# Second products of the gated layer moved to Pool, row maxima taken in four pieces, and all orders drawn up anew

**Profile.** The page is one execution under the profiler, slowest core; times in us unless marked ns, Lnnn a source line. Parts: engine busy times, 40 slices in busy tenths (PEclk is TensorE's granted clock), DMA queues, the critical chain, the costliest instruction groups (busy, mean ns, idle before and its releaser), DMA issues.

```text
span 172.2 us, 4856 instructions; the slowest of 8 cores (170.5 to 172.2 us)
## 1 busy us (share of the span) xinstructions
PE 161.0 (94%) x1850; PEld 150.1 (87%) x1850; DVE 86.4 (50%) x275; ACT 92.4 (54%) x245; POOL 41.7 (24%) x125
## 2 busy tenths in 40 slices
PE   7499999999998889989999999999999799999992
PEld 7398999899987768878899999999999799899992
DVE  3657343347237996677864725437254462542111
ACT  2537786555898454025656564674467427534240
POOL 8302763630004630213075001140012300022000
PEclk9979999999999999999999999999999999999999
DMA  5899999999400996000000000000000000000000
GB/s 118 235 282 338 338 317 360 359 329 343 179 4 0 365 337 280 0 4 0 4 0 4 0 4 0 0 6 0 4 2 4 0 0 4 4 0 15 0 4 15
DMA packets 3654, 18.33 MB, mean 106 GB/s; under 512 B 672, under 2 KB 1840, under 8 KB 2864
## 3 DMA queue, kind: packets, MB, share of 16 engines
q1 hardware_dynamic: 3200, 17.64, 31.3%
q10 hardware_dynamic: 432, 0.38, 1.0%
HBM read 17.89 MB, written 0.13 MB: 105 GB/s over the span
## 4 chain that ended last, share of the span: by engine, by line
PE 76%; ACT 6%; DVE 5%; issue 4%; DMA 4%; POOL 3%; ACTq 1%; DVEq 0%; POOLq 0%
PE psH L1231 27%; PE psY L1231 27%; PE psS L1231 17%; DMA first<-in_first 4%; ACT hT L965 2%; PE psH L1464 2%; PE psM L1231 1%; ACT probs L914 1%; DVE xq L1020 1%; PE psS L1312 1%; ACT L965 1%; DVE m_pad L1111 1%; POOL rstd_heads L756 1%; POOL rstd_experts L756 1%; ACT L914 1%
## 5 line engine op out<-in xcount | busy, mean ns | idle before, releaser
L965 ACT ACTIVATE hT<-psH,small 128x128 f32<-128x128 f32 x128 | 36.5, 372 | 18.3 <-PE psH L1231 15.5
L1231 PE MATMUL psY<-moeA,hT 128*128 128x128 f32 x256 | 35.4, 281 | 1.2 <-DVE x L1173 0.6
L1231 PE MATMUL psH<-xnT,moeA 128*128 128x128 f32 x256 | 34.6, 277 | 0.0
L1231 PEld LDWEIGHTS psY<-moeA,hT 128*128 128x128 f32 x256 | 31.1, 191 | 3.2 <-ACT hT L965 0.9
L1231 PEld LDWEIGHTS psH<-xnT,moeA 128*128 128x128 f32 x256 | 31.4, 192 | 0.6 <-ACT xnT L853 0.2
L1173 DVE SCALAR_TENSOR_TENSOR x<-psY,comb,x 128x128 f32<-128x128 f32 x32 | 11.2, 349 | 27.9 <-PE psY L1231 24.0
L756 POOL TENSOR_TENSOR rstd_experts<-mv_experts,half 128x1 f32<-128x1 f32 x8 | 4.4, 552 | 70.0 <-DVE mv_experts L1014 70.0
L961 ACT ACTIVATE hT<-psH 128x512 f32<-128x512 f32 x16 | 9.6, 597 | 16.5 <-PE psH L1231 15.1
L1231 PE MATMUL psY<-moeB,hT 128*128 128x128 f32 x128 | 18.2, 280 | 0.0
L1231 PE MATMUL psH<-xnT,moeB 128*128 128x128 f32 x128 | 17.8, 276 | 0.0
L1231 PEld LDWEIGHTS psY<-moeB,hT 128*128 128x128 f32 x128 | 15.9, 191 | 0.7 <-issue 0.4
(11 more groups left out here) (176 smaller groups left out, 233.6 us busy)
## 6 DMA issues: line engine op xcount, KB each, us to landing
moeB<-in_moe SPq DMA_DIRECT2D x1, 4096.0 KB, 34.0
moeA<-in_moe SPq DMA_DIRECT2D x1, 4096.0 KB, 16.9
moeA<-in_moe SPq DMA_DIRECT2D x3, 1024.0 KB, 11.9
gated_w<-in_gated SPq DMA_DIRECT2D x1, 1920.0 KB, 21.7
heads<-in_heads SPq DMA_DIRECT2D x3, 516.0 KB, 15.4
moeA<-in_moe SPq DMA_DIRECT2D x2, 512.0 KB, 9.0
heads<-in_heads SPq DMA_DIRECT2D x3, 256.0 KB, 21.8
small<-in_small SPq DMA_DIRECT2D x1, 188.5 KB, 8.8
```

What stands on the lines that cost most here:

```text
L965: last = act.activation(dst[:, cols], bank[:, cols], ACT.Relu if i == 2 else ACT.Gelu, bias=b1)
L1231: return pe.matmul(o, l, r, start=start, stop=stop)
```

**Old kernel.**

| | before |
|---|---|
| time, median of 3 runs | 174.94 us (174.7 to 175.17) |
| the profiled execution's own time | 174.06 us |
| its span, slowest core | 172.2 us |
| spans of the 8 cores | 170.5 to 172.2 us |
| TensorE busy | 161.0 us (94%) |
| VectorE busy | 86.4 us (50%) |
| ScalarE busy | 92.4 us (54%) |
| Pool busy | 41.7 us (24%) |
| TensorE's share of the chain that ended last | 76% |

**Reference program.**

```python
def _L1_ffn_ref(x, Wg, We_gate, We_up, We_down, Ws_gate, Ws_up, Ws_down, Wsg):
    ...
    scores, inds = jax.lax.top_k(gates, TOP_K)
    scores = scores / jnp.sum(scores, axis=-1, keepdims=True)
    g = jnp.einsum('td,ehd->teh', xt, We_gate)
    u = jnp.einsum('td,ehd->teh', xt, We_up)
    h = jax.nn.silu(g) * u
    y_all = jnp.einsum('teh,edh->ted', h, We_down)
    ...
    shared = jax.nn.silu(xt @ Ws_gate.T) * (xt @ Ws_up.T) @ Ws_down.T
    y = y + jax.nn.sigmoid(xt @ Wsg.T) * shared

def _L1_xcond_ref(q, k, v, tau, delta, ...):        # also layers 2 and 3
    scores = jnp.einsum('blhe,bshe->bhls', qh, kh)
    scores = scores * tau[:, None, None, :] + delta[:, None, None, :]
    a = jax.nn.softmax(scale * scores, axis=-1)
    out = jnp.einsum('bhls,bshd->blhd', a, vh).reshape(B, L, D)
    return out @ Wo.T + bo
```

**Modification.** The second product of a gated step goes to Pool. Pool's operand is no longer the up part in PSUM: ScalarE copies it to a new SBUF tile `ups` of two halves, and Pool multiplies `gated_h` by it. A bank is free for step c + 2 once the first product and the copy have read it. The first product waits for the copy too. The maxima of an attention are taken in four instructions of one bank each instead of two of two. All values of `URGENCY` are replaced, so every engine's order may differ in any stage.

```diff
@@ steps(), attention
-        scored = [add("vector", "maxima", *a, n, cost=1.08, after=[mm], rank=0) for n in range(2)]
+        scored = [add("vector", "maxima", *a, n, cost=0.57, after=[mm], rank=0) for n in range(4)]
@@ steps(), gated
-            up = add("tensor", "swish", g, c, cost=0.9, after=[fc, arrive["gated"], chain["hidden"], chain["gelu"] if c < 2 else None, read.get(c - 2)], rank=5)
+            up = add("tensor", "swish", g, c, cost=0.9, after=[fc, arrive["gated"], chain["hidden"], chain["gelu"] if c < 2 else None, read.get(c - 2), taken.get(c - 2)], rank=5)
             chain["hidden"] = up
             tanh_ = add("scalar", "gates", g, c, cost=0.29, after=[up, swished.get(c - 2)], rank=2)
-            swished[c] = add("vector", "silu", g, c, cost=0.338, after=[tanh_, chain["out"]], rank=2)
-            t[c] = read[c] = add("vector", "up", g, c, cost=0.338, after=[swished[c]], rank=2)
+            copied = add("scalar", "up", g, c, cost=0.29, after=[up, t.get(c - 2)], rank=2)
+            swished[c] = add("vector", "silu", g, c, cost=0.338, after=[tanh_, copied, chain["out"]], rank=2)
+            read[c] = swished[c]
+            taken[c] = copied
+            t[c] = add("pool", "up", g, c, cost=0.73, after=[swished[c], copied], rank=2)
@@ URGENCY: every value replaced
...
@@ Pool
+            def up(g, c):
+                n = turn_c(g, c)
+                pool.wait_ge(s["up_ready"], n + 1)
+                pool.wait_ge(s["up_copied"], n + 1)
+                cols = slice(c * 2 * P, (c + 1) * 2 * P)
+                pool.tensor_tensor(gated_h[:, cols], gated_h[:, cols], ups[:, (n % 2) * 2 * P:(n % 2 + 1) * 2 * P], ALU.mult).then_inc(s["hidden_ready"], 1)
@@ ScalarE
+            def up(g, c):
+                n = turn_c(g, c)
+                act.wait_ge(s["swish_ps"], n + 1)
+                if n >= 2:
+                    act.wait_ge(s["hidden_ready"], n - 1)
+                copy_out(ups[:, (n % 2) * 2 * P:(n % 2 + 1) * 2 * P], psH[:, c % 2, 2 * P:4 * P], "up_copied")
@@ VectorE, maxima
-                rows_of = slice(2 * n, 2 * n + 2)
+                rows_of = slice(n, n + 1)
@@ VectorE, silu_step
                 dve.wait_ge(s["silu_ready"], n + 1)
+                dve.wait_ge(s["up_copied"], n + 1)
@@ VectorE
-            def up(g, c):
-                n = turn_c(g, c)
-                dve.wait_ge(s["up_ready"], n + 1)
-                cols = slice(c * 2 * P, (c + 1) * 2 * P)
-                dve.tensor_tensor(gated_h[:, cols], gated_h[:, cols], psH[:, c % 2, 2 * P:4 * P], ALU.mult).then_inc(s["hidden_ready"], 1)
@@ TensorE, shift
-                pe.wait_ge(s["max_ready"], 2 * a + 2)
+                pe.wait_ge(s["max_ready"], 4 * a + 4)
@@ TensorE, swish
                 if c >= 2:
-                    pe.wait_ge(s["hidden_ready"], n - 1)
+                    pe.wait_ge(s["up_ready"], n - 1)
+                    pe.wait_ge(s["up_copied"], n - 1)
@@ TensorE, weigh
-                pe.wait_ge(s["hidden_ready"], last_step + 1)
+                pe.wait_ge(s["up_ready"], last_step + 1)
+                pe.wait_ge(s["up_copied"], last_step + 1)
```

More of the change, by code:

```diff
@@ L262 @@
 URGENCY = {
[L263 to L274, removed]
@@ L408 @@
-    ('vector', 'window_shift', 1): 25, ('vector', 'window_stats', 0): 3, ('vector', 'window_stats', 1): 15, ('vector', 'window_tables'): 9,
+    ('pool', 'experts_root', 0, 0): 18, ('pool', 'experts_root', 0, 1): 2, ('pool', 'experts_root', 1, 0): 24, ('pool', 'experts_root', 1, 1): 9,
+    ('pool', 'experts_root', 2, 0): 25, ('pool', 'experts_root', 2, 1): 13, ('pool', 'experts_root', 3, 0): 15, ('pool', 'experts_root', 3, 1): 17,
+    ('pool', 'halves'): 24, ('pool', 'heads_bias', 0, 0): 23, ('pool', 'heads_bias', 0, 1): 22, ('pool', 'heads_bias', 1, 0): 17,
@@ new lines @@
+    ('pool', 'up', 0, 1): 16, ('pool', 'up', 0, 2): 6, ('pool', 'up', 0, 3): 1, ('pool', 'up', 0, 4): 18, ('pool', 'up', 1, 0): 13,
+    ('pool', 'up', 1, 1): 21, ('pool', 'up', 1, 2): 15, ('pool', 'up', 1, 3): 11, ('pool', 'up', 1, 4): 17, ('pool', 'weights', 0, 0): 16,
+    ('pool', 'weights', 1, 0): 17, ('pool', 'weights', 1, 1): 25, ('pool', 'weights', 2, 0): 29, ('pool', 'weights', 2, 1): 14,
+    ('pool', 'weights', 3, 0): 26, ('pool', 'weights', 3, 1): 6, ('pool', 'window_root', 0): 28, ('pool', 'window_root', 1): 28,
@@ new lines @@
+    ('pool', 'zero_values'): 4, ('scalar', 'comb', 0, 0): 4, ('scalar', 'comb', 0, 1): 20, ('scalar', 'comb', 2, 0): 15, ('scalar', 'comb', 2, 1): 26,
+    ('scalar', 'exp', 0, 0, 0): 18, ('scalar', 'exp', 0, 0, 1): 25, ('scalar', 'exp', 0, 1, 0): 6, ('scalar', 'exp', 0, 1, 1): 20,
+    ('scalar', 'exp', 1, 0, 0): 3, ('scalar', 'exp', 1, 0, 1): 1, ('scalar', 'exp', 1, 1, 0): 6, ('scalar', 'exp', 1, 1, 1): 19,
+    ('scalar', 'exp', 2, 0, 0): 20, ('scalar', 'exp', 2, 0, 1): 6, ('scalar', 'exp', 2, 1, 0): 7, ('scalar', 'exp', 2, 1, 1): 10,
@@ new lines @@
+    ('scalar', 'exp_table'): 22, ('scalar', 'experts_front', 0, 0): 29, ('scalar', 'experts_front', 0, 1): 7, ('scalar', 'experts_front', 1, 0): 26,
+    ('scalar', 'experts_front', 1, 1): 4, ('scalar', 'experts_front', 2, 0): 20, ('scalar', 'experts_front', 2, 1): 6,
+    ('scalar', 'experts_front', 3, 0): 13, ('scalar', 'experts_front', 3, 1): 16, ('scalar', 'gate', 0, 0): 13, ('scalar', 'gate', 0, 1): 17,
+    ('scalar', 'gate', 1, 0): 20, ('scalar', 'gate', 1, 1): 16, ('scalar', 'gate', 2, 0): 11, ('scalar', 'gate', 2, 1): 25,
@@ new lines @@
+    ('scalar', 'gate', 3, 0): 9, ('scalar', 'gate', 3, 1): 25, ('scalar', 'gates', 0, 0): 21, ('scalar', 'gates', 0, 1): 9,
+    ('scalar', 'gates', 0, 2): 17, ('scalar', 'gates', 0, 3): 10, ('scalar', 'gates', 0, 4): 4, ('scalar', 'gates', 1, 0): 11,
+    ('scalar', 'gates', 1, 1): 27, ('scalar', 'gates', 1, 2): 9, ('scalar', 'gates', 1, 3): 15, ('scalar', 'gates', 1, 4): 7,
+    ('scalar', 'gelu', 0, 0, 0): 16, ('scalar', 'gelu', 0, 0, 1): 20, ('scalar', 'gelu', 0, 0, 2): 0, ('scalar', 'gelu', 0, 0, 3): 29,
@@ new lines @@
+    ('scalar', 'gelu', 0, 0, 4): 5, ('scalar', 'gelu', 0, 0, 5): 9, ('scalar', 'gelu', 0, 0, 6): 5, ('scalar', 'gelu', 0, 0, 7): 13,
+    ('scalar', 'gelu', 0, 1, 0): 26, ('scalar', 'gelu', 0, 1, 1): 29, ('scalar', 'gelu', 0, 1, 2): 25, ('scalar', 'gelu', 0, 1, 3): 7,
+    ('scalar', 'gelu', 0, 1, 4): 16, ('scalar', 'gelu', 0, 1, 5): 15, ('scalar', 'gelu', 0, 1, 6): 26, ('scalar', 'gelu', 0, 1, 7): 1,
+    ('scalar', 'gelu', 2, 0, 0): 13, ('scalar', 'gelu', 2, 0, 1): 24, ('scalar', 'gelu', 2, 0, 2): 2, ('scalar', 'gelu', 2, 0, 3): 28,
@@ new lines @@
+    ('scalar', 'gelu', 2, 0, 4): 20, ('scalar', 'gelu', 2, 0, 5): 13, ('scalar', 'gelu', 2, 0, 6): 15, ('scalar', 'gelu', 2, 0, 7): 7,
+    ('scalar', 'gelu', 2, 1, 0): 25, ('scalar', 'gelu', 2, 1, 1): 27, ('scalar', 'gelu', 2, 1, 2): 15, ('scalar', 'gelu', 2, 1, 3): 16,
+    ('scalar', 'gelu', 2, 1, 4): 15, ('scalar', 'gelu', 2, 1, 5): 11, ('scalar', 'gelu', 2, 1, 6): 9, ('scalar', 'gelu', 2, 1, 7): 22,
+    ('scalar', 'gelu', 3, 0, 0): 4, ('scalar', 'gelu', 3, 0, 1): 23, ('scalar', 'gelu', 3, 0, 2): 14, ('scalar', 'gelu', 3, 0, 3): 18,
@@ new lines @@
+    ('scalar', 'heads_front', 2, 0): 1, ('scalar', 'heads_front', 2, 1): 8, ('scalar', 'keys', 0, 0): 27, ('scalar', 'keys', 0, 1): 22,
+    ('scalar', 'keys', 1, 0): 19, ('scalar', 'keys', 1, 1): 3, ('scalar', 'keys', 2, 0): 7, ('scalar', 'keys', 2, 1): 6,
+    ('scalar', 'queries', 0, 0): 5, ('scalar', 'queries', 0, 1): 27, ('scalar', 'queries', 1, 0): 9, ('scalar', 'queries', 1, 1): 8,
+    ('scalar', 'queries', 2, 0): 9, ('scalar', 'queries', 2, 1): 3, ('scalar', 'spread', 0, 0): 28, ('scalar', 'spread', 0, 1): 14,
@@ new lines @@
+    ('tensor', 'den', 0, 0, 0): 17, ('tensor', 'den', 0, 0, 1): 15, ('tensor', 'den', 0, 1, 0): 14, ('tensor', 'den', 0, 1, 1): 5,
+    ('tensor', 'den', 1, 0, 0): 21, ('tensor', 'den', 1, 0, 1): 24, ('tensor', 'den', 1, 1, 0): 20, ('tensor', 'den', 1, 1, 1): 11,
+    ('tensor', 'den', 2, 0, 0): 15, ('tensor', 'den', 2, 0, 1): 7, ('tensor', 'den', 2, 1, 0): 27, ('tensor', 'den', 2, 1, 1): 25,
+    ('tensor', 'down', 0, 0): 21, ('tensor', 'down', 0, 1): 26, ('tensor', 'down', 0, 2): 13, ('tensor', 'down', 1, 0): 24,
@@ new lines @@
+    ('tensor', 'down', 1, 1): 23, ('tensor', 'down', 1, 2): 22, ('tensor', 'experts_front', 0, 0): 19, ('tensor', 'experts_front', 0, 1): 10,
+    ('tensor', 'experts_front', 1, 0): 20, ('tensor', 'experts_front', 1, 1): 20, ('tensor', 'experts_front', 2, 0): 18,
+    ('tensor', 'experts_front', 2, 1): 7, ('tensor', 'experts_front', 3, 0): 9, ('tensor', 'experts_front', 3, 1): 2,
+    ('tensor', 'heads_front', 0, 0): 8, ('tensor', 'heads_front', 0, 1): 4, ('tensor', 'heads_front', 1, 0): 24, ('tensor', 'heads_front', 1, 1): 21,
@@ new lines @@
+    ('tensor', 'logits', 0, 0): 23, ('tensor', 'logits', 0, 1): 28, ('tensor', 'logits', 1, 0): 22, ('tensor', 'logits', 1, 1): 10,
+    ('tensor', 'logits', 2, 0): 9, ('tensor', 'logits', 2, 1): 2, ('tensor', 'logits', 3, 0): 29, ('tensor', 'logits', 3, 1): 6,
```

(61 more changed lines are left out.)

194 lines of the change are left out of this document (55 added, 139 removed).

**Effect.** About level: a run takes 0.46% more time than it did.

The changed kernel took 175.60 us (median of 20 executions, 174.99 to 176.5), the kernel before 174.71 us beside it: ratio 1.0046, 95% interval 1.0026 to 1.0067, so 0.8 us slower (0.0046 x 174.7). Its profiled execution took 175.05 us with a span of 173.0 us on the slowest core; before it was 174.06 with 172.2.

The account below looks back on a forecast made before the run. TensorE was taken to bound the kernel, busy 161.0 of 172.2 us, gains coming only from idle time and padding products. Terms of 0.4 and 0.5 us gave 174.94 - 0.9 = 174.0 us, range 172.9 to 175.7 us.

Parts of the forecast that it names:

- VectorE sets the pace in the gated layer: First gated group: VectorE busy 9.30 of 10 us in one window; five second products taken off there, about 2.1 us.
- 0.5 us of idle time: Around the first gated group: a gain of 0.5 us, about a third of TensorE's 1.76 us idle in one window.
- 0.4 us at one place of the chain: Before the next gated products: second product (0.43 us) leaves the chain, halved maximum lets the first in earlier; 0.4 us gained.
- as the prediction had reckoned (1.18): Gated steps: TensorE may refill a bank after tanh, copy and first product, 0.38 + 0.38 + 0.42 = 1.18 us.
- TensorE gets its bank back no sooner where latency counts: Gated steps: bank refill after 1.18 us instead of 1.22 us, so nothing won where only latency counts.
- A maximum in halves of about 0.58 us: At the chain place: the 1.15 us maximum split into halves of about 0.58 us lets the first product in earlier.
- The new orders elsewhere, counted as nothing: Outside the gated-layer terms: new orders move gaps both ways, counted as nothing.
- The rival named, a longer way through ScalarE and Pool at the weighing: End of both gated groups: weighing delayed 0.6 us each; with order gaps about 175.9 us; slower by over 0.3%: 0.23.
- its other half, the gaps that new orders open: Attention: new orders open gaps of their own, no separate size; part of the rival's 175.9 us.

**Why the prediction was wrong: a gain of about the size foretold, spent on dearer pieces and on orders taken for neutral.**

- **The forecast was 0.9 us faster (174.0 us, range 172.9 to 175.7); measured was 0.8 us slower (ratio 1.0046, 1.0026 to 1.0067).** The time lies inside the range, the sign was wrong.
- **The main cause.** The new orders, which the prediction counted as nothing, and the four pieces of the maxima, which it took to be nearly free, cost more than the gated layer gained. A mark at 28 us, the last of the first group's first products of layer 0, parts the account. Behind the mark both kernels take the same (142.6 us before and 142.5 us changed): a lead of 0.95 us at the end of the gated products shrank to 0.09 us. With the maxima in two pieces it went from 1.13 to 0.60 us, so about 0.5 us were lost apart from the pieces, most of it in layers 2 and 3, and the pieces cost 0.48 us in all. The 0.8 us lie outside: 0.23 us beside the span and, as the remainder, 0.66 us in the first 28 us of the slowest core. With the old orders put back in the opening alone, the changed kernel took 1.0005 times the time before (0.9976 to 1.0034) instead of 1.0046 (1.0026 to 1.0067); 0.15 us of that lie behind 28 us. With the new orders put into the opening of the kernel before, the slowest core's opening grew by 0.40 us (standard error 0.20). Both point to the orders of the opening; how much of the 0.66 us they are is known to 0.2 us at best. With the maxima alone in two pieces again the changed kernel took 1.0008 times the time before (0.9976 to 1.0040).
- **VectorE sets the pace in the gated layer, and the product moved off it is worth 0.5 us of idle time and 0.4 us at one place of the chain: the direction was right, both terms were off, and their sum came near by luck.** TensorE's lead against the 28 us mark went from -0.17 to +0.78 us by the first gated group's last product, 0.95 us where 0.5 was forecast. At the place at 76 us it grew by 0.18 us, where 0.4 was forecast. There the product was to slip in between the smaller maxima, but VectorE took all four in one run, from 75.30 to 77.65 us, before the first product at 77.74. The wait that was left was the row of copy, tanh and product, 1.19 us from the end of one pair of blocks to the refill of its bank (77.03 to 78.22 us), as the prediction had reckoned (1.18).
- **How much of that is the moved product.** With the same operations in the old orders the second group's last gate and up product came only 0.34 us earlier than with the four-piece maxima alone. So the larger part came from the new orders or from both together; the new orders without the moved product were not tried. That TensorE gets its bank back no sooner where latency counts was right: VectorE's wait ahead of the first product grew from 1.8 to 4.0 us in the ten steps, since it now waits for copy and tanh.
- **"A maximum in halves of about 0.58 us": the term that was mis-sized.** A piece over 480 elements took 0.65 us, one over 960 took 1.15 us, so 480 further elements cost 0.50 us and each instruction about 0.15 us beside its elements (0.65 - 0.50). Twelve more instructions are 1.8 us of VectorE, and each attention's transpose of the maxima waits for the last piece. Put alone into the kernel before, the four pieces made the part behind 28 us 0.68 us longer, 0.11 us an attention; taken out of the changed kernel, it became 0.48 us shorter. The planner's own 0.57 us for a piece has the same fault. The Trainium skill (VectorE: DVE Perf Modes, the section on the TRN2 errata) gives a VectorE instruction from PSUM to SBUF 120 cycles plus one an element at 0.96 GHz; by that a piece would be an estimated 0.625 us, of which 0.125 us fixed. The traces have 0.65 and 0.15, a little more, and agree in kind.
- **The new orders elsewhere, counted as nothing: wrong in both directions.** They have a share in the lead at the gated layer, and they lost it again in layers 2 and 3: with the maxima in two pieces the lead fell from 1.03 to 0.74 us between the fourth and the fifth attention's output products (at 76 and 98 us behind the mark), and to 0.53 us at the last product of layer 3's first group; the old orders lost there only what the pieces cost. Which steps do it was not tried. The largest loss to the orders is the one in the opening.
- **The opening.** The new order of Pool sets the first expert layer's square root behind a step that waits for the `keyrows` load, done at 11.3 to 13.1 us and not at the 9.8 us of the plan. On cores at full clock so far the expert layer's first transpose began at 13.2 to 14.4 us instead of 12.0 to 13.6, with waits of up to 1.8 us on TensorE. That itself costs those cores only 0.1 us (openings of 28.83 +- 0.04 and 28.74 +- 0.03 us, over all kernels with the one and the other order of those two steps, 52 and 116 executions); before, some wait for expert weights instead (0.9 and 0.5 us on cores 0 and 2). But more cores have a stretch of 3.4 us or more at the lower clock: 0.46 +- 0.02 of them against 0.34 +- 0.01. The opening of the slowest core was 30.92 +- 0.08 against 30.66 +- 0.06 us. So kernels with that pair of steps in the new order lose about 0.3 us there. These sums are over several chips and kernels, and the swap by itself, in the changed kernel (1.0024, 0.9991 to 1.0057) and in the kernel before (1.0016, 0.9982 to 1.0049), was too small for its own interval. The pair cannot be behind every such stretch either: in the profiled executions 7 of the 10 stretches with the new order and 15 of the 16 with the old one began at 7.3 to 10.1 us, ahead of those steps. The other three with the new order began at 14.5 to 16.0 us, each behind a wait of 1.6 to 1.8 us for the square root's result (3 of 32 cores, against 1 of 56, at 22.9 us, with the old order). The rest of the opening's part is not settled: 0.66 us is a remainder, and the time is that of the slowest of eight cores whose openings scatter by 2 to 4 us within one execution.
- **The clock.** A core of the changed kernel whose TensorE was busy for 2.44 of the 4 us from 10 to 14 us ran from 16.0 to 19.4 us at 1.2 GHz and ended at 173.0 us, the six that had no stretch at that clock at 170.6 to 171.9. The Trainium skill (TensorE: Matmul & The Clock Gate, "What's actually happening") says that the slow clock is the resting state and that activity lifts it; by that, the trace agrees in that the fall came behind a stretch of little work. Two other cores were busy for only 2.64 and 2.67 us in the same 4 us and kept the full clock, so a wait of this kind costs some cores a stretch and others nothing.
- **The rival named, a longer way through ScalarE and Pool at the weighing**, was real and small: the second group's weighing and last products gave back 0.27 us of the lead, not 0.6 us a group. Its 175.9 us came near the measured time all the same, by its other half, the gaps that new orders open; the figure was not added up from stated terms (two times 0.6 us would be 1.2).
- **0.23 us beside the span** were in no row that the prediction read. They appear in every kernel with the products on Pool and in none without; 20 more instructions in ScalarE's program, or the declared semaphore and tile, did not bring them.

**What to carry to other kernels.**

Splitting an instruction to make a queue more flexible costs its fixed part each time: take it from two sizes in the trace (here 1.15 and 0.65 us), not by halving. When all orders are drawn up anew, a gain in one stage says little; look in the planner's list for loads whose landing it puts too early, and for short steps that stand behind them. Where the slowest of eight cores sets the time, compare the stretch behind a late product of the opening apart from the opening itself: between the cores of one execution it repeated to 0.25 us or better here, while medians of whole executions had intervals of 0.3% after ten. Compare the lead only at points where both queues have the same work behind them: a step drawn forward in its queue looks like a gain.

**What the runs showed of the hardware that was not expected.**

- Behind the opening the eight cores of a profiled execution took the same time to 0.04 to 0.24 us in eleven kernels; the openings of the eight cores of one execution ended between 28.1 and 30.5 us in the changed kernel, and in other kernels as late as 32.1 us.
- In the profiled executions a stretch at the lower clock within the kernel lasted 3.4 or 6.8 us. Over 20 executions of the changed kernel, cores with a mean granted clock under 0.9935 had spans some 1.4 us longer than the others (medians of 172.7 and 171.3 us). Such a stretch is not the only way to be late: with the new opening in the kernel before, two cores that never had one reached the mark at 30.4 and 30.6 us.
- A further fetch of 8 KB of instructions near the end of the execution (at 164 to 167 us) left the time beside the span at 1.76 to 1.93 us, as without it.
- The product of 128x256 on Pool took 0.73 us where VectorE took 0.42 us for the same product with one factor in PSUM.
